# A two-layer decoder on one core: a wait split, block products and held sums reordered, a store cut in pieces

### Which function is being tuned?

```python
x = _layernorm(x + _L0_attn_ref(x, ...))                       # 32 heads of 16
x = _layernorm(x + _L0_xattn_ref(x, ctx_4096, ctx_4096, ...))  # 32 heads of 128
x = _layernorm(x + _L0_ffn_ref(x, ...))     # one of each 32 hidden rows is picked
x = _layernorm(x + _L1_attn_ref(x, ...))
x = _layernorm(x + _L1_xattn_ref(x, ctx_4096, ...))            # 16 heads of 96
x = _layernorm(x + _L1_ffn_ref(x, ...))     # silu(g) * u, dequantised weights

# _L0_ffn_ref
idx = jnp.argmax(blk, axis=-1) + jnp.arange(0, INTER, SPARSITY)
h = jax.nn.relu(jnp.einsum('bkm,bm->bk', w1[idx], xf))
out = jnp.einsum('bk,bkm->bm', h, w2t[idx])

# _L1_ffn_ref
h = jax.nn.silu(g) * u
out = jnp.einsum('bsm,hm->bsh', h, Wd)
```

### What was edited?

Four things. (1) The first query weights get a semaphore of their own, and in stage 0 the query product waits for them alone; the key and value products wait for the other two transfers. (2) At the end of stage 2, parts 0 and 1 (products 0 to 3) of the last task are put ahead of the statistics of the task in front. Towards the end of stage 5, all four parts of the last task but one are put ahead of the last quarter of the last task's gate and up products. (3) In stages 2 and 5 the held sum is added to X after part 0 of the last weight set, and no longer in LS; for the very last group, the statistics of tiles 2 and 3 are taken ahead of product 6. (4) The last group is stored in three pieces (tile 0; tiles 1 and 2; tile 3), each after the normalisation of its tiles.

```diff
--- before.py
+++ after.py
@@ -121,6 +121,7 @@
         self.pp_before, self.sc_before = plan.count("pp"), plan.count("sc")
         self.tr_before, self.ou_before = plan.count("tr"), plan.count("ou")
         self.kbd_before = plan.kbds
+        self.norms_before = plan.norms
         self.ropes_before = plan.ropes
         self.added = plan.read["ou", "dve"]
         self.final = stage == STAGES[-1][0]
@@ -491,10 +492,12 @@
                 f4(done, 3)
             if not following:
                 before_last(1)
+                for part in range(2):
+                    f4(task, part)
             if done:
                 self.after(done)
             self.turn_norms(1)
-        for part in range(4):
+        for part in range(2, 4):
             f4(tasks[-1], part)
 
     def feed_forward_1(self, tasks):
@@ -523,12 +526,20 @@
             following = tasks[i + 1] if i + 1 < len(tasks) else None
             if following:
                 g1(following, 0)
-            if i:
+            if i and following:
                 g2(tasks[i - 1], 3)
-            for part in range(3):
-                if following:
-                    g1(following, part + 1)
-                g2(task, part)
+            if following is tasks[-1]:
+                g1(following, 1)
+                g2(task, 0)
+                g1(following, 2)
+                for part in range(1, 4):
+                    g2(task, part)
+                g1(following, 3)
+            else:
+                for part in range(3):
+                    if following:
+                        g1(following, part + 1)
+                    g2(task, part)
             self.finish_norm()
         g2(tasks[-1], 3)
         self.finish_norm()
@@ -751,6 +762,7 @@
         s_x = sem("x_loaded")
         s_ht = [sem(f"xT_{g}_loaded") for g in range(GROUPS)]
         s_x0 = sem("first_quarter_of_xT_loaded")
+        s_wq0 = sem("first_query_weights_loaded")
         s_ctx = sem("ctxT_loaded")
         s_paired = [sem(f"paired_context_{g}_loaded") for g in range(GROUPS)]
         s_w = [sem("weights_even_loaded"), sem("weights_odd_loaded")]
@@ -820,7 +832,7 @@
         n_sets = sum(s for _, k, s in STAGES if k != "ffn1")
         for w in range(n_sets):
             _, kind, sub = set_kind(w)
-            parts = 2 + (sub < 3) + (sub % 2 == 0) if kind == CROSS1 else 2 if kind == "ffn0" else 4 if w else 6
+            parts = 2 + (sub < 3) + (sub % 2 == 0) if kind == CROSS1 else 2 if kind == "ffn0" else 4 if w else 2
             dma_count[w % 2] += 16 * parts
             loaded[w] = dma_count[w % 2]
 
@@ -865,7 +877,7 @@
         def _(sp):
             sp.dma_start(HT[:, :, TOK:TOK + P], x_T[:, 0:P].rearrange("(c p) n -> p c n", p=P)).then_inc(s_x0, 16)
             for c in range(KC):
-                sp.dma_start(W[:, c * 512:(c + 1) * 512], hd_w[0][0][c * P:(c + 1) * P, :]).then_inc(s_w[0], 16)
+                sp.dma_start(W[:, c * 512:(c + 1) * 512], hd_w[0][0][c * P:(c + 1) * P, :]).then_inc(s_wq0, 16)
             sp.dma_start(W[:, 2048:2560].rearrange("p (c n) -> p c n", c=KC),
                          hd_w[0][1].rearrange("(c p) n -> p c n", p=P)).then_inc(s_w[0], 16)
             sp.dma_start(W[:, 2560:3072].rearrange("p (c n) -> p c n", c=KC),
@@ -1011,11 +1023,13 @@
                     load_codes(0)
                     load_scales(0)
                 if st.kind == "LN" and st.final:
-                    sp.wait_ge(s_xn, TILES * (st.n + 1))
                     g = st.group
-                    sp.dma_start(out[g * GT:(g + 1) * GT, :].rearrange("(n p) d -> p n d", p=P),
-                                 X[:, g * TILES:(g + 1) * TILES, :]).then_inc(s_out, 16)
-            sp.wait_ge(s_out, 16 * GROUPS)
+                    for i, j in (((0, 1), (1, 3), (3, 4)) if g == GROUPS - 1 else ((0, TILES),)):
+                        sp.wait_ge(s_xn, TILES * st.n + j)
+                        a, b = g * TILES + i, g * TILES + j
+                        sp.dma_start(out[a * P:b * P, :].rearrange("(n p) d -> p n d", p=P),
+                                     X[:, a:b, :]).then_inc(s_out, 16)
+            sp.wait_ge(s_out, 16 * (GROUPS + 2))
 
         @block.gpsimd
         def _(pool):
@@ -1651,6 +1665,8 @@
                         dve.wait_ge(s_xn, TILES * GROUPS * task.stage - TILES * (GROUPS - 1))
                     parts = (held, held, lower[:, :, 0:256], upper[:, :, 256:512], upper[:, :, 256:512],
                              upper[:, :, 0:256], lower[:, :, 256:512])
+                    if task.last_set and st.part == 1:
+                        dve.wait_ge(s_xsum, 3 * (task.group + 1))
                     for k, u in enumerate(st.ou, 2 * st.part):
                         dst = parts[k]
                         dve.wait_ge(full["ou"], u.n + 1)
@@ -1661,6 +1677,11 @@
                             dve.tensor_copy(dst, src).then_inc(by_dve["ou"], 1)
                         else:
                             dve.tensor_tensor(dst, dst, src, ALU.add).then_inc(by_dve["ou"], 1)
+                    if task.last_set and st.part == 0:
+                        dve.wait_ge(by_dve["ou"], st.ou[1].dve)
+                        for t, h in ((0, 256), (2, 0), (2, 256)):
+                            dst = X[:, at + t:at + t + 2, h:h + 256]
+                            dve.tensor_tensor(dst, dst, held, ALU.add).then_inc(s_xsum, 1)
                 elif st.kind == "D":
                     task = st.task
                     if task.stage == 0:
@@ -1681,11 +1702,6 @@
                     if st.n:
                         dve.wait_ge(s_xn, TILES * st.n)
                     if st.stage == 2:
-                        at = st.group * TILES
-                        held = cross_sum[:, st.group, :].rearrange("p (i n) -> p i n", i=2)
-                        for t, h in ((0, 256), (2, 0), (2, 256)):
-                            dst = X[:, at + t:at + t + 2, h:h + 256]
-                            dve.tensor_tensor(dst, dst, held, ALU.add).then_inc(s_xsum, 1)
                         dve.wait_ge(s_xsum, 3 * (st.group + 1))
                     if st.stage == 1:
                         at = st.group * TILES
@@ -1694,15 +1710,12 @@
                             dve.tensor_tensor(dst, dst, held_of(st.group), ALU.add).then_inc(s_held, 1)
                         dve.wait_ge(s_held, 3 * (st.group + 1))
                     if st.stage == 5:
-                        at = st.group * TILES
-                        for t, h in ((0, 256), (2, 0), (2, 256)):
-                            dst = X[:, at + t:at + t + 2, h:h + 256]
-                            dve.tensor_tensor(dst, dst, gate_held[:, st.group], ALU.add).then_inc(s_gheld, 1)
                         dve.wait_ge(s_gheld, 3 * (st.group + 1))
-                    for i in range(TILES):
+                    last = st.stage == 5 and st.group == GROUPS - 1
+                    for i in range(2 if last else TILES):
                         dve.bn_stats(stats[:, i, :], X[:, st.group * TILES + i, :]).then_inc(s_stat, 1)
                     for i in range(TILES):
-                        dve.wait_ge(s_stat, TILES * st.n + i + 1)
+                        dve.wait_ge(s_stat, TILES * (st.n + 1) if last else TILES * st.n + i + 1)
                         ins = dve.bn_aggr(meanvar[:, i, :], stats[:, i, :])
                     ins.then_inc(s_mv, 1)
                 if st.kind == "LN":
@@ -1774,6 +1787,13 @@
                             dve.wait_ge(s_xn, TILES * GROUPS * task.stage - TILES * (GROUPS - 1))
                     parts = (held, held, lower[:, :, 0:256], upper[:, :, 256:512], upper[:, :, 256:512],
                              upper[:, :, 0:256], lower[:, :, 256:512])
+                    if task.last_set and st.part == 1:
+                        dve.wait_ge(s_gheld, 3 * (task.group + 1))
+                    if task.last_group and st.part == 3:
+                        dve.wait_ge(by_dve["ou"], st.ou[0].dve - 1)
+                        dve.wait_ge(s_mv, st.norms_before)
+                        for i in (2, 3):
+                            dve.bn_stats(stats[:, i, :], X[:, at + i, :]).then_inc(s_stat, 1)
                     for k, u in enumerate(st.ou, 2 * st.part):
                         dst = parts[k]
                         dve.wait_ge(full["ou"], u.n + 1)
@@ -1784,6 +1804,11 @@
                             dve.tensor_copy(dst, src).then_inc(by_dve["ou"], 1)
                         else:
                             dve.tensor_tensor(dst, dst, src, ALU.add).then_inc(by_dve["ou"], 1)
+                    if task.last_set and st.part == 0:
+                        dve.wait_ge(by_dve["ou"], st.ou[1].dve)
+                        for t, h in ((0, 256), (2, 0), (2, 256)):
+                            dst = X[:, at + t:at + t + 2, h:h + 256]
+                            dve.tensor_tensor(dst, dst, held, ALU.add).then_inc(s_gheld, 1)
                     pieces(st, 0, 2)
 
         @block.tensor
@@ -1847,7 +1872,10 @@
```

(5 more changed lines are left out.)

### What did one profiled run look like?

One profiled execution on the slowest core, in us unless ns is written; L12 is line 12 of the kernel. 1 busy time (PEld: TensorE's weight loads), 2 busy tenths in 40 slices (PEclk: granted clock), 3 DMA queues, 4 the chain that ended last, 5 costly groups with the idle time before them and its releaser, 6 DMA issues.

```text
span 3580.8 us, 43559 instructions
## 1 busy us (share of the span) xinstructions
PE 3460.8 (97%) x15948; PEld 2313.5 (65%) x15976; DVE 2088.7 (58%) x3587; ACT 1136.6 (32%) x2075; POOL 1147.8 (32%) x1188
## 2 busy tenths in 40 slices
PE   7999999999999999988999889999999999999997
PEld 5665667766776677666888766665665565555554
DVE  6784444444444444455777878744454336888875
ACT  3443322222222222222111134424343334444430
POOL 4555343434344443433233345510011101121211
PEclk9999999999999999999999999999999999999999
DMA  5001000000000000000000200011010000111101
GB/s 187 30 1 42 1 30 1 30 1 30 1 30 30 1 30 1 13 16 1 24 13 24 54 26 13 1 50 37 18 37 21 26 18 24 36 47 36 48 18 47
DMA packets 88943, 97.93 MB, mean 27 GB/s; under 512 B 24448, under 2 KB 63744, under 8 KB 88096
## 3 DMA queue, kind: packets, MB, share of 16 engines
q1 hardware_dynamic: 88736, 95.14, 8.7%
HBM read 90.94 MB, written 4.19 MB: 27 GB/s over the span
## 4 chain that ended last, share of the span: by engine, by line
PE 89%; DVE 7%; issue 2%; ACT 1%; POOL 1%; DMA 0%; SPq 0%; DVEq 0%; POOLq 0%; another core or an unknown queue 0%; ACTq 0%
PE pp L1812 37%; PE ou L1969 11%; PE ou L1812 6%; PE sc L1812 5%; PE ou L2093 5%; PE pp L2013 5%; PE ou L2062 5%; PE sc L1895 3%; PE tr L1913 3%; PE ou L1930 2%; PE ou L1948 2%; PE sc L1902 1%; PE sc L1884 1%; DVE small L1703 1%; DVE X L1713 1%
## 5 line engine op out<-in xcount | busy, mean ns | idle before, releaser
L1812 PE MATMUL pp<-HT,W 128*128 128x512 f32 (+1 forms) x3392 | 1096.7, 477 | 21.4 <-DMA W<-hd_v 10.1
L1812 PEld LDWEIGHTS pp<-HT,W 128*128 128x128 f32 x3392 | 544.1, 193 | 474.4 <-issue 459.8
L1081 POOL TENSOR_TENSOR E<-E,small 128x512 f32<-128x512 f32 x256 | 264.6, 1055 | 1073.1 <-DVE small L1487 1073.1
L1053 POOL TENSOR_TENSOR SW<-SW,AUX 128x512 f32<-128x512 f32 x160 | 203.9, 1274 | 381.7 <-ACT SW L1218 381.6
L1217 ACT ACTIVATE SW<-pp 64x512 f32<-64x512 f32 x160 | 95.2, 595 | 656.8 <-PE pp L1812 656.7
L1812 PE MATMUL ou<-W,OT 128*128 128x512 f32 x640 | 285.4, 593 | 0.6 <-ACT OT L1369 0.6
L1223 ACT ACTIVATE E<-E 128x512 f32<-128x512 f32 x256 | 160.2, 629 | 376.6 <-DVE E L1596 375.4
L1536 DVE TENSOR_TENSOR QT<-pp,AUX 128x512 f32<-128x512 f32 x128 | 88.1, 689 | 304.8 <-ACT SW L1218 304.8
L1812 PEld LDWEIGHTS pp<-W,HT 128*128 128x128 f32 x1792 | 234.2, 191 | 16.3 <-issue 15.8
L1812 PE MATMUL pp<-W,HT 128*128 128x128 f32 (+1 forms) x1792 | 237.8, 290 | 0.0
L1594 DVE TENSOR_REDUCE small<-sc 128x8 f32<-128x512 f32 (+1 forms) x256 | 175.9, 687 | 89.4 <-PE sc L1884 43.7
(11 more groups left out here) (203 smaller groups left out, 5537.9 us busy)
## 6 DMA issues: line engine op xcount, KB each, us to landing
W<-cross_q SPq DMA_DIRECT2D x8, 1024.0 KB, 5.5
W<-cross_o SPq DMA_DIRECT2D x8, 1024.0 KB, 8.5
W<-cross_q SPq DMA_DIRECT2D x8, 768.0 KB, 4.8
W<-cross_o SPq DMA_DIRECT2D x8, 768.0 KB, 7.3
X<-x_tok SPq DMA_DIRECT2D x4, 1024.0 KB, 14.9
HT<-ctx_T SPq DMA_DIRECT2D x4, 1024.0 KB, 15.7
HT<-ctx_T SPq DMA_DIRECT2D x16, 256.0 KB, 5.0
out<-X SPq DMA_DIRECT2D x4, 1024.0 KB, 4.3
```

What stands on the lines that cost most here:

```text
L1053: pool.tensor_tensor(sw3, sw3, sinv, ALU.mult).then_inc(s_swsin, 1)
L1081: pool.tensor_tensor(e3, e3, rinv[:, n % 4, 0:blocks].unsqueeze(2).to_broadcast([P, blocks, 512 // blocks]), ALU.mult).then_inc(s_prob, 1)
L1812: ins = pe.matmul(ps, lhsT, rhs, start=i == 0, stop=i == len(pairs) - 1)
```

### How fast was the old version?

| | us |
|---|---|
| median of 3 runs | 3580.55 (3580.19 to 3581.21) |
| the profiled execution | 3582.57 |
| its span | 3580.8 |
| TensorE (PE) busy | 3460.8 (97%) |
| VectorE (DVE) busy | 2088.7 (58%) |
| ScalarE (ACT) busy | 1136.6 (32%) |
| GpSimd (POOL) busy | 1147.8 (32%) |
| chain of waits | PE 89%, DVE 7%, issue 2% |
| idle of TensorE until hd_v landed | 10.1 |

### Did it help?

About level: a run takes 0.18% less time than it did.

| | before | changed |
|---|---|---|
| median of 12 runs | 3582.4 us (3579.8 to 3585.03) | 3576.14 us (3569.24 to 3580.4) |
| the profiled execution, its span | 3582.57, 3580.8 us | 3579.12, 3577.0 us |
| TensorE busy | 3460.8 us | 3467.9 us |
| VectorE busy | 2088.7 us | 2087.9 us |

The ratio is 0.9982, with a 95% interval of 0.9973 to 0.999: 6.3 us faster, between 3.6 and 9.7 us. The forecast was 11 us, and a time of 3569.5 us.

A forecast was written before the change was run, and what follows sets the result against it. TensorE, busy 97% of the span, was taken to bound most of the kernel. From 3580.55 us, 4.5 us between the stages and 6.5 us at the end came off: about 3569.5 us, range 3564.5 to 3575.

The forecast's parts named there:

- Start: First query product begins a few microseconds before 10.11 us; no gain, as TensorE then idles longer for VectorE.
- Between the stages: Stage 2 to next attention: last product 3.6 us earlier, held sums leaving the statistics counted half; together 4.5 us.
- the feared loss: Slower case: held sums ahead of later additions in eight groups hold TensorE up 1.9 us each; 3585 us, chance 0.03.
- End: After TensorE's last products: earlier last normalisation and last quarter stored alone; together 6.5 us.
- The first term: At the end: last normalisation at about 3571 us instead of 3576.0, a gain of 5 us.

The follow-up runs named there:

- the end alone: Only the stage 5 edits and the store in three pieces, against the kernel before: 3577.91 us against 3582.75, ratio 0.9986.
- the change between the stages alone: Only products 0 to 3 ahead of the statistics and stage 2's held sums moved, against the kernel before: 3575.34 us against 3582.75, ratio 0.9982.

### Why was the prediction right in direction and wrong in size?

**Main cause of the measured 6.3 us.** It is the sum of two gains that show in every trace with the edit and one that shows only in some. Lining up ScalarE's activations between traces, the new end saves 3.7 us, the held sums moved in the last weight set of stage 2 save 1.6 us, and the stretch between stage 2 and stage 3 (2018 to 2119 us) saved nothing in one trace of the changed kernel and 3.6 us in another. What the last one saves is set by TensorE's clock: with short idle products put into TensorE's waits there, the granted clock of the stretch went from 0.88 (0.93 in the other trace) to 1.00, the gain in it became 5.9 us, and the median fell from 3576.14 to 3568.94 us. About 3 us of that trace's gain lie behind the stretch, where no edit lies.

**Start: no gain expected, none seen.** The step said that an earlier first product would only lengthen the later wait for VectorE. TensorE began at 8.28 instead of 10.11 us, and its wait for VectorE grew from 2.90 to 3.41 us. The remaining 0.4 us is the earlier landing of the positions; a second trace of the same kernel was 1.0 us behind at 52 us. It was not timed by itself.

**Between the stages: 4.5 us forecast, 0 and 3.6 us in two traces.** The forecast was 3.6 us from block products put ahead of the statistics of the group in front, and the rest from held sums that leave the statistics. The order of work was read rightly (though it is VectorE that has to empty the banks, while TensorE waits): additions of the last group began at 2052.23 us (forecast near 2051.6), and the last block product started 2.7 us earlier in a trace that was 0.7 us behind at that point. The step that failed was the silent one, that TensorE's products keep their length when its waits are moved. In the kernel before, TensorE was at 1.2 GHz part of the time around its long wait (mean 0.74 from 2051 to 2064 us) and at 2.4 GHz all the time from 2106 to 2119 us. With the wait cut into short ones it was at 0.89 in the first piece and at 0.87 in the second, where it hardly waits and every slow product counts.

Against the trace of the kernel before, the changed kernel still led by 3.1 us when the fourth attention unit's mask product began (2086.89 instead of 2089.99 us); that unit lost 1.3 us of it and the quarter at 2111.96 us 1.6 us, 6.33 instead of 4.70, and by 2119 us nothing was left. All three traces with the new order and no idle products have this slow quarter, and neither of the two with the old order has it; why the clock falls just there, behind nearly the same waits as before (1.50 and 0.73 us), stays open.

Against the trace with idle products in the waits the slow products cost about 1.4 us on the first unit's scores (3.1 instead of 1.7 us with its mask product), 1.3 us from the fourth unit's mask product at 2086.89 us to the quarter behind it (4.7 instead of 3.4 us), 1.6 us on the quarter at 2111.96 us, and some 2 us on a product and transposes near 2028 us, which took as long in the trace of the kernel before: together the difference of 6 us over that stretch. The Trainium skill, "TensorE: Matmul & The Clock Gate", Part 1, says that the array's clock has two levels set by how busy TensorE has been of late, and that the number of slow products at a kernel's start varies from run to run. These traces show such a variation in mid-kernel: the same kernel had 0.88 in one trace and 0.93 in the other over the same work, and its runs went from 3569 to 3581 us.

**Held sums: the feared loss was in the main a gain.** The prediction's way to a slower kernel was that held sums moved ahead would hold TensorE up by 1.9 us in each group. In stage 2 they left a place where they did hold it up: a wait of 1.33 us for VectorE near 2014 us is gone, and 1.6 us are gained by 2018 us in every trace with that edit. Some 0.5 us of it is lost right behind, in a new wait of 0.64 us for VectorE at 2019.14 us.

**End: 6.5 us forecast, 3.7 us measured.** The forecast was 5 us from an earlier last normalisation and 1.5 us from the store in pieces. The first term failed: that normalisation gained 2.4 us. Two things in front of it took longer than the forecast allowed. The normalisation of group 2 in front of the last group's additions took 3.46 us where some 2 were counted, while GpSimd did block sums beside it. And the second product of the last group waited 5.95 us until 3558.16 us for GpSimd, which was given the block sums only behind group 2's reciprocal deviation (ended 3554.73 us; their last input came at 3553.88 us, from VectorE, behind the same group's statistics), and then ran at 1.2 GHz, 2.05 us instead of 1.03 (before, it was the third product that took 2.04 us, behind a wait of 4.25 us at 3559.04 us). VectorE stood idle for 1.35 us until 3560.24 us for it. The prediction named GpSimd's block sums as work in front, but gave them no size. The store gave 1.3 us, near its forecast.

**What stays open.** With the end alone the kernel gained 4.8 us (interval 1.8 to 8.2), with the change between the stages alone 7.4 us (3.6 to 9.7), with all of it 6.3 and 8.7 us in two series. The parts add up to more than the whole, but the intervals overlap; how often each pattern of the clock comes in the long run is not settled by these runs.

### What carries over to other kernels?

Where one engine is 97% busy, a wait that is removed only counts if the engine keeps its speed behind it: check the granted clock of the stretch and the length of equal products before and after, not only the waits. Short cheap products inside waits that cannot be removed can be worth as much as the reordering: here the median fell by 7.2 us on top of 6.3, and in the stretch itself the trace gained 6.0 and 2.3 us on the two traces of the changed kernel. In the kernel before, such filling gave 2.3 us with an interval that holds zero; why so little is not shown. One trace of each kernel can misplace a gain by 2 to 4 us where the clock varies. And when work is moved to the front, follow the other engines' lists as well: VectorE stood idle for 1.35 us at the end here, for a product that waited for GpSimd.

### What was not expected of the hardware?

- One kernel, unchanged, ran from 3568.9 to 3581.4 us, and in one series in two groups 8 us apart, with granted clocks of 0.991 and 0.988; before the change the spread was 5 us.
- With waits of 0.8 to 3.2 us, one behind the other with work between, TensorE spent parts of a stretch at 1.2 GHz (mean 0.88 over 101 us); 54 idle products of 128x512 in its waits brought it to 1.00.
- The same four-tile normalisation took VectorE 1.92 us with GpSimd idle, 2.32 us (at 3530.78 us) beside one block sum of 1.01 us and 3.46 us beside four, 3.3 us in all. No run took the block sums away, so the cause is argued, not shown.
